# Attention over edges: TensorE's sums moved from before to behind the turns and queries of a step, and block numbers loaded at their first use in the loop

## The diff under test

In the loop of `steps`, the block numbers were loaded at the head of the body; now they are loaded inside the first operation that needs them. On TensorE that is `query` in the body's first step, on VectorE `add_first`. In TensorE's list `sums` goes from the third place to the last.

```diff
             with eng.Fori(1, quads) as i:
                 g0 = eng.snap(i * R)
-                if block_op:
+                loaded = []
+
+                def block(x):
                     n = back[block_op]
-                    b = blocks_of(engine, g0 - n)
+                    if not loaded:
+                        loaded.extend(blocks_of(engine, g0 - n))
+                    return loaded[x + n]
                 for q in range(R):
-                    one(g0, i, q, (lambda x: b[x + n]) if block_op else None, lambda x: True)
+                    one(g0, i, q, block, lambda x: True)
...
-            steps(pe, ENG.PE, ((round_spots, 1), (pick_values, 2), (sums, 4), (turn, 0), (query, 1)), query)
+            steps(pe, ENG.PE, ((round_spots, 1), (pick_values, 2), (turn, 0), (query, 1), (sums, 4)), query)
```

## The computation

```python
inv_sqrt_dk = 1.0 / np.sqrt(DK).astype(np.float32)
Q = (nodes @ wq + bq).reshape(n, H, DK)          # n 6250, H 8, DK 16
K = (nodes @ wk + bk).reshape(n, H, DK)
V = (nodes @ wv + bv).reshape(n, H, DK)
row, col = (edge_index[0], edge_index[1])
Qr = Q[row]
scores = (Qr * K[col]).sum(-1) * inv_sqrt_dk
ef = (edge_attr @ we + be).reshape(-1, H, DK)
scores = scores + (Qr * ef).sum(-1) * inv_sqrt_dk
es = jnp.exp(scores)
denom = jax.ops.segment_sum(es, row, num_segments=n)
w = es / (denom[row] + 1e-08)
msg = w[..., None] * V[col]
out = jax.ops.segment_sum(msg, row, num_segments=n).reshape(n, -1)
return out @ wo + bo
```

## Baseline

| | before |
|---|---|
| time, median of 3 runs | 4266.74 us (4264.29 to 4281.97) |
| profiled execution | 4264.66 us |
| its span | 4262.9 us |
| PE busy | 3697.5 us (87%) |
| DVE busy | 2651.2 us (62%) |
| ACT busy | 1612.7 us (38%) |
| POOL busy | 3024.0 us (71%) |
| chain that ended last | PE 54%, POOL 21%, issue 11%, DVE 5% |

### Profiler output for the unedited kernel

The page is one execution under the profiler, slowest core; times in us unless marked ns, Lnnn a source line. Parts: engine busy times, 40 slices in busy tenths (PEclk is TensorE's granted clock), DMA queues, the critical chain, the costliest instruction groups (busy, mean ns, idle before and its releaser), DMA issues.

```text
span 4262.9 us, 87384 instructions
## 1 busy us (share of the span) xinstructions
PE 3697.5 (87%) x23947; PEld 2574.1 (60%) x23948; DVE 2651.2 (62%) x5756; ACT 1612.7 (38%) x4192; POOL 3024.0 (71%) x2979
## 2 busy tenths in 40 slices
PE   5557777539999999999997699999999999999994
PEld 3234444224454454544544488888888888888883
DVE  8999999431131131311312588888888888888887
ACT  0036666330010010100101366666666666666661
POOL 3158877777777777777777577777777777777771
PEclk8979999869999999999999799999999999999997
DMA  9524545559989999899898366666666666666662
GB/s 371 231 82 167 217 163 216 180 174 331 355 302 357 336 319 357 296 357 348 309 358 271 104 172 179 179 177 178 176 177 179 177 179 178 178 177 179 177 179 51
DMA packets 497663, 969.12 MB, mean 227 GB/s; under 512 B 280679, under 2 KB 298035, under 8 KB 495688
## 3 DMA queue, kind: packets, MB, share of 16 engines
q1 hardware_dynamic: 347736, 630.30, 45.0%
q0 software_dynamic: 118704, 243.11, 18.7%
q10 hardware_dynamic: 31168, 95.09, 6.8%
HBM read 767.81 MB, written 200.41 MB: 227 GB/s over the span
## 4 chain that ended last, share of the span: by engine, by line
PE 54%; POOL 21%; issue 11%; DVE 5%; DMA 2%; ACT 1%; DVEq 0%; POOLq 0%; ACTq 0%; SPq 0%
PE ps L1154 30%; POOL records L1032 12%; POOL kv L1744 8%; PE ps L1805 5%; PE ps L1823 5%; PE ps L1809 4%; PE ps L1798 2%; PE ps L1815 2%; PE ps L1132 1%; DMA kv<-kv_table,rec 1%; PE ps L1778 1%; PE ps L1776 1%; PE ps L1438 1%; DVE kq L1982 1%; DVE kq L1981 1%
## 5 line engine op out<-in xcount | busy, mean ns | idle before, releaser
L1032 POOL DMA_INDIRECT records<-recs,pos x1562 | 1620.7, 1038 | 479.3 <-issue 470.7
L1744 POOL DMA_INDIRECT kv<-kv_table,rec x1314 | 1311.6, 998 | 482.9 <-issue 386.7
L1154 PE MATMUL ps<-adj,mh 128*128 128x500 f16 (+1 forms) x6370 | 1309.0, 366 | 6.5 <-DVE mh L1305 5.7
L1154 PEld LDWEIGHTS ps<-adj,mh 128*128 128x128 f16 x6370 | 619.5, 97 | 674.9 <-issue 7.2
L1326 DVE TENSOR_TENSOR adj<-adj,quarter 128x128 f16<-128x128 f16 (+25 forms) x305 | 46.0, 209 | 777.1 <-DMA adj<-adj_full 769.4
L1809 PE MATMUL ps<-we,at 128*128 128x256 f32 x1616 | 466.2, 381 | 0.0
L1192 ACT ACTIVATE sc<-sc 128x1 f32<-128x1 f32 x6 | 1.2, 203 | 1216.2 <-DVE sc L1274 1216.2
L1823 PE MATMUL ps<-msg,ohf 128*128 128x136 f32 x3232 | 449.1, 282 | 6.6 <-DVE msg L1989 6.5
L1805 PE MATMUL ps<-qn,oht 128*128 x3232 | 445.7, 281 | 3.6 <-ACT at L1872 1.2
L866 ACT ACTIVATE blk<-ps 128x490 f16<-128x490 f32 x625 | 335.7, 586 | 228.0 <-PE ps L795 227.0
L1805 PEld LDWEIGHTS ps<-qn,oht 128*128 128x128 f32 x3232 | 392.7, 192 | 45.2 <-issue 44.0
(11 more groups left out here) (326 smaller groups left out, 5167.3 us busy)
## 6 DMA issues: line engine op xcount, KB each, us to landing
adj<-adj_full SPq DMA_DIRECT2D x420, 875.0 KB, 6.2
x1t<-kv_table SPq DMA_DIRECT2D x303, 256.0 KB
adj_full<-blk SPq DMA_DIRECT2D x12, 6125.0 KB
records<-deg ACTq DMA_DIRECT2D x1, 56576.0 KB, 169.9
rec<-records SPq DMA_DIRECT2D x404, 136.0 KB
records<-recs,pos POOLq DMA_INDIRECT x1562
recs<-in_edge_attr ACTq DMA_DIRECT2D x18, 1344.0 KB, 13.3
kv<-kv_table,rec POOLq DMA_INDIRECT x1314
```

The lines of the kernel that those rows point to most:

```text
L1032: G.indirect_dma_start(out=k.rec_d, out_offset=bass.IndirectOffsetOnAxis(ap=k.pos[:, at:at + 1], axis=0), in_=k.recs[:, q, j, :], in_offse ...
L1154: last = mm(bank, mh[:, part, hi, :], adj[:, c, x * width:(x + 1) * width], start=(hi == 0 and part == 0), stop=True, skip_group_check=True)
L1744: G.indirect_dma_start(out=kv[:, q, j, :], out_offset=None, in_=k.kv_d, in_offset=bass.IndirectOffsetOnAxis(ap=rec[:, q, j, RD:RD + 1].bit ...
```

## Measured

Run time went up by 31.9%.

| | before | after |
|---|---|---|
| time, median | 4264.22 us | 5626.55 us |
| profiled execution's span | 4262.9 us | 5624.1 us |
| PE busy | 3697.5 us (87%) | 4192.9 us (75%) |
| DVE busy | 2651.2 us (62%) | 2663.8 us (47%) |
| ACT busy | 1612.7 us (38%) | 1611.2 us (29%) |

The kernel became slower by 1362 us: the ratio is 1.3185 with a 95% interval of 1.3163 to 1.3207. The direction was forecast, the size was not. VectorE and ScalarE do the same work as before, spread over more time. TensorE makes the same number of matmuls (23947) and is busy for 495 us more, so its matmuls have become slower as well.

A forecast was written before the change was run, and what follows sets the result against it. TensorE was taken as the attention's bound before; the sums' new place closes a ring with VectorE. At 6.05 us a step against 4.27 us, 404 steps cost 719 us more, the loads about cancelling: 4985 us, range 4860 to 5120 us.

The forecast's parts named there:

- The ring: In each attention step, VectorE's first add waits for TensorE's sums, and TensorE's next turn for VectorE's one-hot; 719 us more.
- The ring's length: Attention step: 5.97 us summed, about 5.8 us with shorter steps, 6.05 us with ScalarE, against 4.27 us before.
- The term for ScalarE: ScalarE's second ring, lifting values after the adds, then copies for the query, adds 0.2 to 0.3 us.
- the two steps that lack a spot or a window's keys: One attention step in four lacks the spot, one the window's keys; this lowers 5.97 to about 5.8 us.
- The ring's path: VectorE's first add to end of spot, 1.92 us, then TensorE's turn, query and sums, 3.75 us, plus handovers.
- the two handovers: Passing work between TensorE and VectorE in each attention step, estimated at 0.3 us together.
- The loads at first use: Later block-number loads remove 48.7 us of loop-head gaps, cost up to 0.5 us in one step of four; about cancel.
- TensorE's clock: In the attention's ring, TensorE's sums, turn and query were priced at 3.75 us together, in whichever order.

## Afterwards

### Why the prediction was right in its direction and too low by half

The main cause of the measured 1362 us is a ring between two engines that work through their lists in order. TensorE makes the sums last in a step; VectorE needs them for its adds, and behind the adds stand the message and the next one-hot, without which TensorE can't go on with its next step. With the sums made for a group one step nearer and VectorE's adds moved ahead of its score, and with the sums still last and the loads still late, the kernel took 4711.1 us in place of 5626.6 us: 915 us came back, part of them from TensorE's clock, which rose with it from 0.84 to 0.98. With the bare ring, that is the changed kernel with TensorE's block numbers loaded at the loop's head and three unused products behind every set of sums, which kept the clock at 1.00, it took 5111.6 us, 847 us above the kernel before.

Point by point:

- **The ring.** The prediction said that the sums' new place closes a ring and that TensorE would stand idle for VectorE's answer in each step. Right: after every set of sums TensorE idles 1.6 to 2.1 us.
- **The ring's length.** It was summed from durations before to 6.05 us a step. Measured on the bare ring it was 6.38 us: 6.01 us in the step where TensorE waits for VectorE alone (the sum for it was 5.97 us); 6.63 us where the query waits 0.36 us for ScalarE's copies; 6.52 us where the turn waits 0.28 us for ScalarE's packing; and 6.35 us where the turn waits for VectorE's `spot`, the one-hot of the loaded window, and the query starts as ScalarE's last copy ends. The term for ScalarE, 0.2 to 0.3 us in three steps of four, was too small, and the two steps that lack a spot or a window's keys, which were taken to be shorter, were not. This is 128 of the missing microseconds (847 against 719).
- **The ring's path.** That 5.97 us and 6.01 us lie so close is in part luck. The sum ran through VectorE's one-hot and left `pick_values` out of TensorE's part. In three steps of four TensorE waits first for VectorE's message, with which `pick_values` begins, and the one-hot is made while that runs. In the step of 6.01 us VectorE's part from the first add to the message's end is 1.33 us and not 1.92 us, TensorE's part is 4.28 us with `pick_values` and not 3.75 us, and the two handovers, which were estimated at 0.3 us together with no row behind them, are 0.25 and 0.15 us.
- **The loads at first use.** The prediction let them cancel against the gap at the loop's head. This step failed. With the later loads alone and the sums in their old place the kernel took 4432.2 us, 168 us more than before; with TensorE's loads put back at the loop's head and TensorE kept busy it fell from 5285.2 to 5111.6 us, by 174 us. Ahead of one query in four TensorE idles 1.44 us after the change, 1.79 us with the later loads alone, where the prediction allowed at most half a microsecond. The load itself takes 1.93 to 1.94 us of TensorE's instruction stream in every one of these kernels. At the loop's head it began with 1.7 us of matmuls still queued, and 0.5 us of idle time showed; now it begins behind a turn that ends 0.9 us later. With three unused products put between that turn and the query, the idle time fell to 0.65 us.
- **TensorE's clock.** The prediction priced TensorE's part of the ring, 3.75 us, at the durations of before, when the granted clock was 1.00. This is the larger step that failed. After the change the granted clock is 0.84 in the attention: in two steps of four it is 0.50, and the query of eight matmuls takes 2.07 us where it takes 1.06 to 1.15 us at 1.00. With three unused products put into TensorE's idle time behind each set of sums, and three more ahead of the loads, the clock stayed at 1.00 and the time fell to 5285.2 us, 341 us less with more work. The Trainium skill, TensorE: Matmul & The Clock Gate, Part 1: The HAM clock gate, says that TensorE's half clock is its default state, "and activity releases the throttle"; the traces agree, as the clock is 0.84 with TensorE idle after each set of sums, and 1.00 with that idle time filled.
- **The two together.** The load gap and the clock are not independent. With TensorE's loads back at the loop's head and nothing else, 342 us came back, not 174: without the gap, 109 of 351 queries were at half clock, where it had been two of every four. The half clock costs 173 us with the loads at the head (5284.4 less 5111.6) and 341 us with them in the step.

The sum that holds, then, each term the difference of two measured kernels:

```
before                                              4264.2
ring alone, at full clock                  + 847.4  5111.6
loads ahead of the query, at full clock    + 173.6  5285.2
half clock in two steps of four            + 341.3  5626.6
```

The prediction had the first of these terms, at 719 us, and took the other two for zero. The two kernels in the middle were run twice each, on different occasions, and the kernel before ran at 4260 to 4284 us on these, so each term is good to some 20 us. What stays open is how much of the ring's three steps with ScalarE is ScalarE's alone: no run took ScalarE's operations out of it.

### What to carry to other kernels

When an operation moves back in one engine's list, write down the ring that its new place closes: who waits for it, what stands behind that wait in the other engine's list, and which of that the first engine needs next. Sum every branch of the ring, the third engine's too. Then ask what the new idle time does to the durations in the sum: prices read from a busy TensorE at 2.4 GHz did not hold here once it paused in each step, and that was 341 us that no removed or added instruction explains. Put a load of registers where the engine has long work queued ahead of it: the same 1.93 us cost 0.5 us of idle time behind 1.7 us of queued matmuls and 1.44 us at its first use, where the work just before it was short.

### What the runs showed of the hardware that was not expected

- TensorE fell to half clock in pauses that were short: the idle times in a round were 1.61 to 2.11 us and the 1.44 us of the load gap, with matmuls between them. With 1.6 to 2.1 us pauses alone, one step of four was at half clock, in some rounds two (0.92 granted on average); with the load gap too, two steps (0.84); in the kernel with the later loads alone, with one pause of 1.79 us in about 18 us, the clock was 0.98.
- Useless matmuls made the kernel faster: three products of 128x256 a step, about 1.3 us of work in an idle time of 1.6 us and more, took off 173 us with TensorE's loads at the loop's head, and 341 us with the loads late and three more products ahead of them.
- The half clock was as regular as the loop: from 2609.2 to 5374.0 us TensorE's load came 91 times, 30.72 us apart on average, and from 2600 to 5000 us half of the queries (156 of 313) were at half clock, the same two of every four.
- A load of eight registers took 1.93 us in TensorE's instruction stream and 0.60 us in VectorE's (medians of 91 each in the changed kernel), and the query behind TensorE's load started only when it was done.
- A wait that the profile put down to VectorE's scores was the engine's own load of registers; the scores had ended 0.9 us before the query, and the semaphore asked for older ones. The load's own row told it: it ended at about 3502.0, 0.4 us before the query.
